# Units of the mixture-of-experts FFN computed already turned, with the last attention sums ahead of the last weighing

## The diff under test

The hidden units come out turned: for each chunk of 128 hidden units, the expert's 128 x 128 block of W1 is the stationary operand and the masked tokens (104 or 120 columns) move, with the four experts and the bias added up in one bank. The second half is masked like the first, and its selection by VectorE is gone. The transposes of the hidden units and the copies behind them are gone, as GELU reads the bank and writes the turned units. The biases are float32 rows by chunk, loaded by four small transfers at partitions 0, 32, 64 and 96, where two float32r parts had been split off by ScalarE and VectorE. GELU's table is asked for ahead of the first GELU. In the attention's tail the last unit's last chunks are added up apart from GpSimd's sum, which is joined last; the last unit's sums stand ahead of its last weighing on TensorE; and its inverses are spread, copied and multiplied in two halves. The inverse of unit 6 is taken three slots later, the result of unit 5 one slot later.

The diff, cut to its core:

```diff
--- before.py
+++ after.py
@@ -148,8 +148,8 @@
         w1_sb = sb("w1_sb", [D, E, FF])
-        b1_sb = ring_flat[0:E, 4 * RAW + 2 * L:4 * RAW + 2 * L + FF]
-        b1_r = sb("b1_r", [E, 2, FF], F32R)
+        b1_sb = sb("b1_sb", [128, 128])
         wo_sb = sb("wo_sb", [128, MB, D])
...
@@ -157,15 +157,15 @@
         first = sb("first", [128, 2])
-        onehot = sb("onehot", [128, 2, E])
-        onehot_b = sb("onehot_b", [128, 1, E], BF16)
+        onehot = sb("onehot", [128, 2, D], BF16)
         ident_b = sb("ident_b", [128, 128], BF16)
-        masked = gauss[:].rearrange("p n t -> p (n t)")[:, 0:E * NT[0]].rearrange("p (e t) -> p e t", e=E)
-        chosen = sb("chosen", [E, NT[0]], F32R)
+        chosen = sb("chosen", [128, 2, max(NT)])
+        gelu_loaded = sb("gelu_loaded", [128, 1])
         spent = [c[:].rearrange("p c d -> p (c d)") for c in ctx_nat]
-        pre = spent[0][:, 0:2 * FF].rearrange("p (h f) -> p h f", h=2)
-        act_h = spent[1][:, 0:2 * FF].rearrange("p (h f) -> p h f", h=2)
+        masked = [area[:, 0:E * NT[h]].rearrange("p (e t) -> p e t", e=E) for h, area in enumerate((gauss[:].rearrange("p n t -> p (n t)"), spent[0]))]
         hT = spent[2][:, 0:2 * MB * max(NT)].rearrange("p (h m t) -> p h m t", h=2, m=MB)
...
@@ -229,6 +228,9 @@
+        INVERT_AT = {k + (4 if n == SENT - 1 else 1): n for k, n in SUMS_AT.items()}
+        TAKE_AT = {k + (9 if n == SENT - 2 else 8): n for k, n in SUMS_AT.items() if n < SENT - 1}
         def unit(n):
@@ -280,6 +282,9 @@
         def max_ps(n):
...
+        def hidden_ps(h, n):
+            return ps[:, n, 0:NT[h]]
@@ -298,10 +303,11 @@
         FFN_BANK = GATE_BANK
-        EXPERT_BANK = (0, (MAX_BANK, U_BANK, MAX_BANK + 1, U_BANK + 1))
-        HIDDEN = ((0, 0, MB, 1), (1, 0, MB // 2, 2), (1, MB // 2, MB, 1))
-        Y_BANK = (0, GATE_BANK)
+        MAP_BANK = (MAX_BANK + 1, MAX_BANK)
+        Y_BANK = (U_BANK + 1, GATE_BANK)
+        HIDDEN = ((0, 0, 2), (0, 2, MB), *((1, n, n + 1) for n in range(MB)))
         WARM_BANK = (4, 7)
...
@@ -331,6 +336,8 @@
             sp.dma_start(wr_sb[:], d["w_router"]).then_inc(s["ffn_in"], 16)
+            for n in range(MB):
+                sp.dma_start(b1_sb[32 * n:32 * n + E, :], d["b1"][:, 128 * n:128 * (n + 1)]).then_inc(s["ffn_in"], 16)
...
@@ -627,18 +634,22 @@
-            def spread_recip(n):
-                QB = NQ[unit(n)[0]] // 4
-                need(pe, "recip_done", n + 1)
+            def spread_recip():
+                QB = NQ[1] // 4
+                need(pe, "recip_done", UNITS)
                 for i in range(4):
-                    m = mm(ps[:, max_ps(n), i * QB:(i + 1) * QB], recips[0:QB, n % 2, i:i + 1].to_broadcast((QB, 128)), ident[0:QB, 0:QB], start=True, stop=True)
-                m.then_inc(s["recip_spread"], 1)
+                    m = mm(ps[:, MAP_BANK[i // 2], i * QB:(i + 1) * QB], recips[0:QB, 1, i:i + 1].to_broadcast((QB, 128)), ident[0:QB, 0:QB], start=True, stop=True)
+                    if i % 2:
+                        m.then_inc(s["recip_spread"], 1)
             def project(h, quarter):
...
                     need(pe, "masked", h)
+                if h and quarter == 2:
+                    need(pe, "u_taken", UNITS + 1)
                 for n in range(H // 4 * quarter, H // 4 * (quarter + 1)):
...
@@ -646,34 +657,42 @@
             def logits(h):
                 if h == 0:
-                    pe.wait_ge(s["ffn_in"], 48)
+                    pe.wait_ge(s["ffn_in"], 48 + 16 * MB)
                 pe.wait_ge(s["xT_sb"], 5 + h)
...
-            def expert_bias(e):
-                need(pe, *(("recip_done", UNITS - 1), ("u_taken", UNITS - 1), ("recip_copied", 1), ("u_taken", UNITS))[e])
-                for part in range(2):
-                    mm(ps[0:NT[1], EXPERT_BANK[1][e], 0:FF], ident_r[0:E, e:e + 1].to_broadcast((E, NT[1])), b1_r[:, part, :], start=(part == 0), stop=(part == 1))
-            def first_experts(which):
-                out = ps[0:NT[0], EXPERT_BANK[0], 0:FF]
+            def choose(h):
+                pe.wait_ge(s["routed"], h + 1)
+                pe.wait_ge(s["ident_b_made"], 1)
+                mm(ps[:, FFN_BANK, 0:NT[h]], onehot[0:NT[h], h, :], ident_b[0:NT[h], 0:NT[h]], start=True, stop=True).then_inc(s["chosen_ps"], 1)
+            def repeat(h, which, bank):
+                pe.wait_ge(s["routed"], h + 1)
+                for n, e in enumerate(which):
+                    m = mm(ps[:, bank, n * NT[h]:(n + 1) * NT[h]], onehot[0:NT[h], h, e:e + 1].to_broadcast((NT[h], D)), ident_b[0:NT[h], 0:NT[h]], start=True, stop=True)
+                m.then_inc(s["repeated"], 1)
+            def hidden_bias(h, n):
+                pe.wait_ge(s["chosen_done"], h + 1)
+                mm(hidden_ps(h, n), b1_sb[32 * n:32 * n + E, :], chosen[32 * n:32 * n + E, h, 0:NT[h]], start=True, stop=False, skip_group_check=True)
+            def experts(h, n, which=range(E)):
                 for e in which:
-                    if e == 0:
-                        need(pe, "copied", SLOTS)
-                        for part in range(2):
-                            mm(out, chosen[:], b1_r[:, part, :], start=(part == 0), stop=False)
-                    m = mm(out, masked[:, e, :], w1_sb[:, e, :], start=False, stop=(e == E - 1))
+                    if h and n == 0:
+                        need(pe, "masked", 2 + e // 2)
+                    m = mm(hidden_ps(h, n), w1_sb[:, e, 128 * n:128 * (n + 1)], masked[h][:, e, :], start=False, stop=(e == E - 1), skip_group_check=True)
                 if E - 1 in which:
...
-            def expert(e, part):
-                cols = slice(part * FF // 2, (part + 1) * FF // 2)
-                if part:
-                    need(pe, "selected", e + 1)
-                mm(ps[0:NT[1], EXPERT_BANK[1][e], cols], xT3[:, 1, 0:NT[1]], w1_sb[:, e, cols], start=False, stop=True, skip_group_check=True).then_inc(s["expert_ps"], 1)
+            def output(h, chunks):
+                for n in chunks:
+                    need(pe, "gelu_done", 3 + n if h else 1 + n // 2)
+                    m = mm(ps[0:NT[h], Y_BANK[h], 0:D], hT[:, h, n, 0:NT[h]], wo_sb[:, n, :], start=(n == 0), stop=(n == MB - 1))
+                if MB - 1 in chunks:
+                    m.then_inc(s["y_ps"], 1)
             def ffn(step, which):
@@ -768,36 +766,42 @@
                 beside(k, 1)
+                if k == END - 1:
+                    sums(UNITS - 1)
                 if k >= WEIGH_LAG:
...
                 beside(k, 2)
-            sums(UNITS - 1)
-            expert_bias(0)
-            spread_recip(UNITS - 1)
-            expert_bias(1)
-            first_experts((0,))
+            spread_recip()
+            need(pe, "copied", SLOTS)
+            hidden_bias(0, 0)
+            experts(0, 0)
             for n in range(4):
                 project(1, n)
-            first_experts((1, 2))
-            expert_bias(2)
+            hidden_bias(0, 1)
+            experts(0, 1)
+            need(pe, "u_taken", UNITS - 1)
+            hidden_bias(0, 2)
+            experts(0, 2)
             turn_tokens("3", xn3, 1, FFN_BANK)
-            expert_bias(3)
+            hidden_bias(0, 3)
+            experts(0, 3, (0, 1))
             logits(1)
-            first_experts((3,))
-            for e in range(E):
-                expert(e, 0)
-            turn_hidden(0)
-            for e in range(2):
-                expert(e, 1)
-            turn_hidden(1)
-            for e in range(2, E):
-                expert(e, 1)
-            output(0)
-            output(1)
-            turn_hidden(2)
-            output(2)
+            experts(0, 3, (2, 3))
+            output(0, (0, 1))
+            repeat(1, (0, 1), MAP_BANK[0])
+            choose(1)
+            repeat(1, (2, 3), MAP_BANK[1])
+            output(0, (2, 3))
+            for n in range(MB):
+                hidden_bias(1, n)
+            experts(1, 0)
+            for n in range(1, MB):
+                experts(1, n)
+                output(1, (n - 1,))
+            output(1, (MB - 1,))
...
         def _(act):
@@ -868,34 +872,28 @@
                     need(act, "prob_added", max_count(max(c - RING, (c - RING) // CH * CH + 1)))
-                if c == RING - 3:
-                    need(act, "b1_lo", 1)
                 a(kept(c), score_ps(c), ACT.Copy).then_inc(s["copied"], 1)
             def exponential(c):
...
-            def copy_recip(n):
-                need(act, "recip_spread", n + 1 - SENT)
-                need(act, "u_taken", n)
-                a(sum_recip[:, 0:NQ[unit(n)[0]]], ps[:, max_ps(n), 0:NQ[unit(n)[0]]], ACT.Copy).then_inc(s["recip_copied"], 1)
+            def copy_recip(part):
+                cols = slice(part * NQ[1] // 2, (part + 1) * NQ[1] // 2)
+                need(act, "recip_spread", part + 1)
+                need(act, "u_taken", SENT)
+                a(sum_recip[:, cols], ps[:, MAP_BANK[part], cols], ACT.Copy).then_inc(s["recip_copied"], 1)
```

(161 more changed lines are left out.)

12 lines of the change are left out of this document (1 added, 11 removed).

## What the kernel has to compute

```python
x = x + L0_attn(layernorm(x))                     # LSTM positions, Gaussian weights
x = x + L0_xattn(layernorm(x), ctx, ctx)          # 16 heads, 1500 keys, + bO
x = x + L0_ffn(layernorm(x))                      # below
# x: (32, 56, 128), ctx: (32, 1500, 128)

def L0_ffn(x):                                    # E = 4 experts, 128 -> 512 -> 128
    expert_idx = argmax(x @ W_router)
    h = gelu(einsum('th,ehi->tei', x, W1) + b1)
    intermediate = einsum('te,tei->ti', one_hot(expert_idx), h)
    y = intermediate @ Wo + bo + x
    return layernorm(y) * ln_gamma + ln_beta
```

## Baseline

| | before |
|---|---|
| time, median of 3 runs | 262.98 us |
| time of the profiled execution | 264.22 us |
| span of the profiled execution, slowest core (4) | 262.5 us (cores 259.3 to 262.5) |
| mean granted TensorE clock, by core | 0.978 to 0.990 |
| PE busy | 235.9 us, 90% |
| DVE busy | 184.0 us, 70% |
| ACT busy | 144.5 us, 55% |
| POOL busy | 107.6 us, 41% |

### Its profile

The page is one execution under the profiler, slowest core; times in us unless marked ns, Lnnn a source line. Parts: engine busy times, 40 slices in busy tenths (PEclk is TensorE's granted clock), DMA queues, the critical chain, the costliest instruction groups (busy, mean ns, idle before and its releaser), DMA issues.

```text
span 262.5 us, 4397 instructions; the slowest of 8 cores (259.3 to 262.5 us)
## 1 busy us (share of the span) xinstructions
PE 235.9 (90%) x1398; PEld 160.4 (61%) x1398; DVE 184.0 (70%) x535; ACT 144.5 (55%) x390; POOL 107.6 (41%) x129
## 2 busy tenths in 40 slices
PE   0677885999999999999999999999989999979993
PEld 0445564487666667677876766667756664446762
DVE  2466667457889987988778867965598887761165
ACT  3346665255757666866677756854565785600041
POOL 6200000100004654666566766764377588800101
PEclk9999999999999999999999999999999999985899
DMA  5886433583000000200310110300020050110000
GB/s 104 220 241 232 112 96 94 103 238 91 5 0 1 5 0 3 31 1 4 15 17 1 15 21 0 23 11 2 0 37 1 3 37 3 13 25 0 2 0 17
DMA packets 14721, 11.98 MB, mean 46 GB/s; under 512 B 1590, under 2 KB 13542, under 8 KB 14698
## 3 DMA queue, kind: packets, MB, share of 16 engines
q1 hardware_dynamic: 14698, 11.71, 21.1%
HBM read 11.58 MB, written 0.13 MB: 45 GB/s over the span
## 4 chain that ended last, share of the span: by engine, by line
PE 69%; DVE 11%; DMA 5%; issue 4%; ACT 4%; POOL 4%; SPq 1%; POOLq 0%; DVEq 0%
PE ps L579 22%; PE ps L614 21%; PE ps L486 6%; DMA ring<-ctxT 5%; PE ps L643 3%; POOL prob_sum L440 3%; PE ps L546 3%; PE ps L511 2%; PE ps L626 2%; PE ps L667 2%; DVE run_max L1169 2%; ACT cell_t L821 2%; PE ps L601 1%; DVE cell_parts L1067 1%; PE ps L657 1%
## 5 line engine op out<-in xcount | busy, mean ns | idle before, releaser
L440 POOL TENSOR_TENSOR prob_sum<-prob_sum,ring 125x416 f32<-125x416 f32 (+1 forms) x75 | 85.2, 1136 | 39.8 <-ACT ring L878 21.7
L614 PE MATMUL ps<-ring,ctx_nat 125*128 125x416 f32 (+1 forms) x192 | 86.3, 541 | 0.3 <-ACT ring L878 0.3
L874 ACT ACTIVATE ring<-ps 125x416 f32<-125x416 f32 (+1 forms) x96 | 51.7, 540 | 28.8 <-DVE run_max L1169 19.2
L1184 DVE TENSOR_TENSOR ring<-ring,ps 125x480 f32<-125x480 f32 (+2 forms) x114 | 60.7, 540 | 0.0
L878 ACT ACTIVATE ring<-ring 125x416 f32<-125x416 f32 (+1 forms) x96 | 54.5, 572 | 9.8 <-DVE ring L1184 9.8
L579 PE MATMUL ps<-q_hi,ctxT_hi 128*125 128x416 f32 (+1 forms) x96 | 53.1, 553 | 0.0
L1169 DVE TENSOR_TENSOR run_max<-run_max,ps 125x480 f32<-125x480 f32 (+2 forms) x77 | 45.1, 586 | 4.6 <-PE ps L579 3.6
L614 PEld LDWEIGHTS ps<-ring,ctx_nat 125*128 125x128 f32 x192 | 35.5, 190 | 9.5 <-issue 4.6
L579 PE MATMUL ps<-q_lo,ctxT_hi 128*125 128x416 f32 (+1 forms) x96 | 35.2, 367 | 0.0
L579 PE MATMUL ps<-q_hi,ctxT_lo 128*125 128x416 f32 (+1 forms) x96 | 35.1, 365 | 0.0
L486 PEld LDWEIGHTS ps<-lstm_h,whh 22*20 22x20 f32 x396 | 15.1, 101 | 30.4 <-DVE lstm_h L1074 28.1
(11 more groups left out here) (152 smaller groups left out, 276.5 us busy)
## 6 DMA issues: line engine op xcount, KB each, us to landing
ctx_nat<-ctx SPq DMA_DIRECT2D x4, 750.0 KB
ring<-ctxT SPq DMA_DIRECT2D x2, 750.0 KB, 13.6
w_sb<-w SPq DMA_DIRECT2D x1, 1024.0 KB, 8.7
sum_recip<-recip_mem SPq DMA_DIRECT2D x4, 208.0 KB, 4.8
ctx_nat<-ctxT SPq DMA_DIRECT2D x1, 750.0 KB, 10.5
u_sum<-ctxT SPq DMA_DIRECT2D x1, 750.0 KB, 7.7
sum_recip<-recip_mem SPq DMA_DIRECT2D x3, 240.0 KB, 4.5
ring<-wqT SPq DMA_DIRECT2D x1, 512.0 KB, 5.2
```

The costliest lines, as they stand in the source:

```text
L440: g.tensor_tensor(summed, kept(c - 1) if j == 1 else summed, kept(c), ALU.add).then_inc(s["prob_added"], 1)
L614: mm(u_ps(n), ctx_nat[unit(n)[1]][0:CR, j, :], kept(c), start=(j == 0), stop=(j == CH - 1)).then_inc(s["weighted"], 1)
L874: a(kept(c), score_ps(c), ACT.Copy).then_inc(s["copied"], 1)
L1184: m = v.tensor_tensor(kept(c)[:, cols], kept(c)[:, cols], ps[0:CR, max_ps(n), cols], ALU.subtract)
```

## Forecast, written ahead of the run

From about 231.6 us one chain through TensorE was taken to bound the kernel: its work's order and length, and waits on VectorE. Terms 3.1 + 0.2 - 0.4 = 2.9 us gained gave 260.1 us, range 258.5 to 261.9.

## On the chip

The kernel now needs 1.6% less time.

The changed kernel takes 259.47 us (median of 4 runs, 258.71 to 260.24) against 263.28 us of the kernel before beside it (262.89 to 263.78): a ratio of 0.9843, 95% interval 0.9810 to 0.9876. It is 3.8 us faster. The profiled execution took 258.98 us; its slowest core is core 1 with a span of 257.3 us, and its cores lie further apart than before (253.0 to 257.3 us).

A forecast was written before the change was run, and what follows sets the result against it.

The forecast's parts named there:

- Earlier sums: Attention's end: with GpSimd's sum joined last, VectorE's additions and the last sums end about 1.2 us earlier.
- Delaying unit 6's inverse: Attention's tail: the delayed inverse might cost its own round trip; no size given, left to the range.
- The projection's start: Second half's projection, after the last sums: starts at 238.2 instead of 241.35 us, some 3.1 us earlier.
- The ten short passes: TensorE between last sums and projection: ten passes of 120 columns at half clock, 0.26 us each, some 2.4 us.
- the clock takes part back: Work drawn forward lies more in the 236 to 241 us stretch, where the clock is at 0.50; 0.4 us taken off.
- Behind the projection: Second half's FFN: little gained, as TensorE's passes replace selections, transposes and copies; 0.2 us in the sum.
- the 7.2 forecast: Second half, routing to last output: 48 passes, masking and copying, one GELU; 7.2 us against some 7.4 before.
- The other side: Short passes keep the 1.2 GHz level to the end; 48 last passes cost 6.6 us more, about 266 us; slower 0.05.

The follow-up runs named there:

- FFN part alone: Changed kernel with the attention's tail put back to what it was, keeping the turned form and biases by chunk: 260.79 us, ratio 0.9875 to the kernel before.
- tail alone: Kernel before with only the new attention tail, its FFN keeping bias products, standing tokens and selection: 265.64 us against 264.07 us, ratio 1.0039.

## Review

### Why the prediction was right in its time and wrong about the clock

**The main cause.** The kernel became 3.8 us faster (263.28 to 259.47 us) mainly because TensorE's queue between the last sums and the second half's projection lost its thin bias products (four rows by 512 columns) and the long first expert of the first half, and because what replaces them in the turned form is short and costs nothing net behind the projection. At full clock this stretch became 1.7 us shorter. The second part is the clock: TensorE ran at half clock for 2.1 us behind the pipeline instead of 6.7. Of the 4.95 us by which the mean span of the eight cores fell, some 2.8 us are work and waits, the pipeline included, and some 2.2 us clock. With the FFN part alone the kernel took 260.79 us, a ratio of 0.9875 where the whole change has 0.9843; with the attention's tail alone it gained nothing (1.0039). With four products of four rows by 512 columns put back into the changed kernel it took 262.45 us, 3.0 us more. With the old work merely moved behind the projection the time did not change (264.60 against 263.85 us, 1.0023): the projection began 2.65 us sooner after the weighing, 0.93 us of it at equal clock, and 2.61 us were lost behind it.

**Where the time went, at full clock.** From the end of the full run of weighings to the projection the kernel before takes 6.47 us on cores that keep their clock (seen there with dense products in TensorE's wait), the FFN part alone 5.68 (one core), the tail alone 6.28, both 4.76. For the last two 0.81 us are taken off, one weighing, as it stands behind the sums there. The two parts help each other: the tail gives 0.2 us by itself and 0.9 us when TensorE's queue is short, since only then does the projection wait for what the tail brings sooner: with the FFN part alone VectorE's last product ended at 234.82 us and the projection's weights were loaded at 234.87, while with the tail alone that product ended 1.1 us before TensorE came to the projection. Behind the projection the FFN is 0.29 us shorter.

**A term that the prediction did not have: the pipeline.** Up to the end of the weighing the mean gained 0.77 us, and the forecast counted nothing there. Cores differ in their start and in an early fall of the clock, but on cores without that fall the pipeline takes 155.1 us from the first scores to the last, where it was 155.8; it is 155.1 with the FFN part alone and 155.8 with the tail alone. So the FFN part gives these 0.7 us. Some 0.5 us of them lie in the pipeline's first rounds (13.1 us from the first scores to the first unit's maximum, not 13.6), where ScalarE and VectorE split the biases before (0.61 and 0.67 us). That the split is the reason is not shown, as no run takes it out alone.

**Earlier sums: right in size.** The prediction put them 1.2 us earlier once GpSimd's sum is joined last. From the end of 96 weighings to the first sums it was 1.8 us, and it is now 1.5 less 0.81, so 1.1 us. Delaying unit 6's inverse cost nothing: VectorE went from its last addition straight to that unit's product (231.39 plus 0.66, next at 231.96 on core 1).

**The projection's start: right in size, by luck.** It was put 3.1 us earlier; between the slowest cores of the two profiles it is 3.4 us (241.35 to 237.92). Two prices were wrong and cancel. The ten short passes were priced at 2.4 us, at half clock; they took 1.4 us (236.55 to 237.92), because the clock was full again. The last weighing, moved behind the sums, was left about 0.5 us by the forecast's sum; at half clock it held TensorE for 1.75 us (233.06 to 234.81).

**The step that failed: "the clock takes part back", 0.4 us.** The prediction took the fall of the clock as fixed in time and let the work drawn forward run into it. It is not fixed: it follows what TensorE does. The mean time at half clock behind 228 us fell from 6.7 to 2.1 us, and the projection's 32 passes took 3.67 us on every core instead of 4.85 in the mean. Neither part of the change did this alone: the half-clock time was 5.5 us with the FFN part alone and 5.9 us with the tail alone. The clock gave back, in the mean, 1.0 us ahead of the projection (2.71 less the 1.71 at full clock) and 1.18 us in it, about 2.2 us, where the forecast had 0.4 us of loss. The Trainium skill, "TensorE: Matmul & The Clock Gate", section "What's actually happening", has the gate set by how busy the array has been; this case's traces agree that the clock follows the work: with the changed kernel's wait filled with dense products the mean time at half clock fell from 2.1 to 0.1 us. They also show a busy engine at half clock: with the thin products put back TensorE was busy 4.00 of 4.00 us in two stretches one behind the other, both at a granted 0.50.

**Why the time shows less of it.** The forecast of 2.9 us against the 3.8 us measured looks closer than its terms were. In the profiled executions the mean span fell by 4.95 us and the slowest core's by 5.2 us (262.5 to 257.3), but that execution of the kernel before was 0.9 us above its median, and the time is that of the slowest core. On that one, in the changed kernel, the clock still fell: its span is 257.3 us where the best core has 253.0, and 1.7 of these 4.3 us were lost to the clock between the sums and the projection, 1.4 to an early fall in the pipeline, and 1.2 to a later start. With dense products in the wait before the sums every core keeps its clock behind the pipeline but for 1 us on one, and the changed kernel takes 256.53 us, 2.9 us less.

**Behind the projection: right that little is gained, by two errors that cancel.** Forecast were 0.2 us, measured 0.29. From the one-hot rows to the last output pass it took 6.4 us, not the 7.2 forecast, mostly because the eight bias passes cost 0.43 us until the experts start, not 0.98. But the turning of the second half's tokens came later: from the projection's end to the one-hot rows it is 5.1 us, where it was 4.5, since the first half's second and third chunks stand ahead of it and the fourth beside it.

**The other side.** The strongest rival was that short passes hold the clock at the 1.2 GHz level to the end, 266 us. It did not happen: in the changed kernel the projection ran at full speed on every core. Short passes of 128 rows are no guarantee of that either, as with the FFN part alone, which has the same ones, one core was at half clock for 10.1 us. Four products of four rows added to the changed kernel raised the mean half-clock time from 2.1 to 8.0 us; that it was their rows, and not their length and place, is not shown.

### What to carry to other kernels

When one engine's queue is the chain, look at what stands in it between a wait and the work that the next wait hangs on: a faster producer brings nothing (the tail alone, 1.0039) until that queue is short. Moving work behind the critical piece only helps as far as a wait there has room for it; here the 2.3 us of layer norm took the turned form with 0.5 us left over, and the old form with 2.6 us left over. An added matmul can cost more than its own duration when the clock is near a fall: four passes of 1.29 us cost 3.0 us here. A few dense products in a known wait ahead of a chain may be worth more than another reordering (256.53 against 259.47 us), but judge it by the slowest core.

### What the runs showed of the hardware

Four passes of four rows and 512 columns, 1.29 us at full clock, raised the time at half clock from 2.1 to 8.0 us in the mean, although TensorE had no idle time from the first pair of them on (read on one core, where the clock had fallen 0.9 us before that pair). Filling TensorE's wait of 1.5 us in the changed kernel took the half-clock level away almost wholly; filling the 1.8 us in the kernel before, whose thin products stayed, did so on three of eight cores only.

Which core loses its clock changes from run to run. The same program left cores 4.3 us apart in one execution, 1.2 us of which were a later start. A core's clock can also fall once in the pipeline: on four cores of the changed kernel's profile the clock was 0.97 between 57 and 110 us, and their pipeline took 1.4 to 1.6 us longer than that of the others (155.1 us from the first scores to the last).

Bias products by chunk at partitions 0, 32, 64 and 96, one behind the other, followed each other closely: eight passes of 120 columns took 0.43 us from the first one's start to the next product's (247.63 to 248.06), 0.05 us each, where a lone pair at one position takes 0.39 us before the next begins. The Trainium skill, "TensorE: Matmul & The Clock Gate", section "The mechanism" of the part on packing small matmuls, says that matmuls in different row groups of the array overlap. The trace agrees with it, though no run puts the eight passes at one position for comparison.
